# A three-layer decoder block: the cross-attention output product in three parts, and one position table for all heads

### Which function is being tuned?

```python
x = layernorm(x + self_attention(x))          # 16 heads of 16 channels, causal, rotary factors by head
# cross-attention, 16 heads of 64 channels
q, k, v = x @ Wq + bq, ctx @ Wk + bk, ctx @ Wv + bv
logits = einsum('bhqd,bhkd->bhqk', q, k) / sqrt(64) + causal + slopes[h] * (i - j)
concat = softmax(logits) @ v                  # 256 tokens x 1024 channels
x = layernorm(x + concat @ Wo + bo)
x = layernorm(x + int8_matmul(quantise(x), weight_q) + bias)
```

### What was edited?

The o2 product becomes three float32r products of high and low parts. `wo` is split once at the start (high part on ScalarE, low part on VectorE). `y2` is split in every batch on GpSimd, one copy and one subtraction for each of the eight pairs of heads; TensorE waits for these. The o2 steps go from 4-7 to 5-8, and norm, scales and division go one step later each, with the quantisation left at step 13. The 16 position slices become one table `rel_mask`; the slope is given as the scale of the same instruction, and `wq` and `bq` are scaled by head at the start. The freed table memory had also been scratch of the setup; the scratch moves, and the 15 later loads are now issued only when the first setup work on VectorE is done.

```diff
-    (0, "q0", -1), (1, "k0", -1), (2, "q1", -1), (3, "k1", -1), (7, "o2", -2), (8, "v0", -1),
+    (0, "q0", -1), (1, "k0", -1), (2, "q1", -1), (3, "k1", -1), (8, "o2", -2), (8, "v0", -1),
...
-O2_STEPS = (4, 5, 6, 7)
+O2_STEPS = (5, 6, 7, 8)
...
-        alibi = sb("alibi", [P, H, T])
+        rel_mask = sb("rel_mask", [P, T])
...
-        y2T = sb("y2T", [P, H // 2, T])
+        y2 = sb("y2", [P, H // 2, T])
+        y2T_hl = [sb(f"y2T_{n}", [P, H // 2, T], f32r) for n in "hl"]
...
+                if loaded is loaded_rest:
+                    sp.wait_ge(setup_dve, FIRST_SETUP)
                 for dst, src in loads:
                     sp.dma_start(dst, src).then_inc(loaded, 16)
...
+            def split_pair(i, b, p):
+                t = H + 2 * p + 1
+                use, _, _ = out_use(i, t if p < 5 else t - STEPS)
+                n = H * b + 2 * p
+                wait_alone(pool, out_taken, use + 1)
+                if p == 0:
+                    if there(b - 1):
+                        wait_done(pool, i, "o2")
+                nc.gpsimd.tensor_copy(y2T_hl[0][:, p], y2[:, p]).then_inc(y2_split, 1)
+                pool.wait_ge(y2_split, n + 1)
+                nc.gpsimd.tensor_tensor(y2T_hl[1][:, p], y2[:, p], y2T_hl[0][:, p].bitcast(f32), ALU.subtract
+                                        ).then_inc(y2_split, 1)
...
+                    for p in range(5, H // 2):
+                        split_pair(i, b, p)
                     deviation(1, b)
...
+                    for p in range(2):
+                        split_pair(i, i - 1, p)
                 if there(i):
                     deviation(0, i)
+                if there(i - 1):
+                    for p in range(2, 5):
+                        split_pair(i, i - 1, p)
...
-                for h in range(H):
-                    nc.vector.scalar_tensor_tensor(alibi[:, h], rel, 8.0 * slopes[h], mask2,
-                                                   ALU.mult, ALU.add).then_inc(setup_dve, 1)
-                dve.wait_ge(loaded_rest, 16 * REST_LOADS)
+                dve.wait_ge(loaded_rest, 16 * REST_LOADS)
+                for h in range(H):
+                    of_head = wq_raw[:, :, h * D2:(h + 1) * D2]
+                    nc.vector.tensor_scalar(of_head, of_head, float(q_scales[h]), None, ALU.mult).then_inc(setup_dve, 1)
+                nc.vector.tensor_tensor(bq_c[:], bq_c[:], q_scale[:], ALU.mult).then_inc(setup_dve, 1)
...
-                                in1=(mask1 if kind == 1 else alibi[:, h])[:, T - (hi - lo):T],
-                                scale=-0.25 if kind == 1 else -0.125, scalar=BIG, op0=ALU.add, op1=ALU.min,
+                                in1=(mask1 if kind == 1 else rel_mask)[:, T - (hi - lo):T],
+                                scale=-0.25 if kind == 1 else -slopes[h], scalar=BIG, op0=ALU.add, op1=ALU.min,
...
-                        if t == 8:
+                        if t == 9:
                             wait_taken(dve, i, "o2")
                             norm_statistics(1, b)
-                        if t == 9:
+                        if t == 10:
                             norm_moments(1, b)
-                        if t == 10:
+                        if t == 11:
                             norm_apply(1, b, x2)
-                        if t == 11:
+                        if t == 12:
                             row_scales(b)
-                        if t == 12:
+                        if t == 13:
                             divide(b)
-                        if t == 13:
                             quantise(b)
...
-                for k in range(half * chunks, (half + 1) * chunks):
-                    done = nc.tensor.matmul(proj_bank[bank_n][:, q * C:(q + 1) * C], y2T[:, k, q * P:(q + 1) * P],
-                                            wo_s[:, k], start=(k == 0), stop=(k == N2 // P - 1))
+                steps = [(k, w, s) for k in range(half * chunks, (half + 1) * chunks) for w, s in PRODUCTS]
+                for n, (k, w, s) in enumerate(steps):
+                    done = nc.tensor.matmul(proj_bank[bank_n][:, q * C:(q + 1) * C],
+                                            y2T_hl[s][:, k, q * P:(q + 1) * P], wo_hl[w][:, k],
+                                            start=(half == 0 and n == 0), stop=(half == 1 and n == len(steps) - 1))
```

More of the change, by code:

```diff
@@ L155, in units_at, with q_scales_of @@
     return [what for step, what, _ in units_of(i) if step == t]
+def q_scales_of():
+    start = 2 ** (-2 ** (-(np.log2(H) - 3)))
+    return (1 / (8 * np.float32(start * start ** np.arange(H)).astype(np.float64))).astype(np.float32)
 def wait(engine, sem, value):
@@ L165, in build @@
 def build(nc, x, ctx_in, w_attn, bqk, bqk_swapped, bv1, w_proj, b_proj, wq, bq, wk, bk, wv, bv, wo, bo,
-          wf, wf_scale, bf, ident_in, rel_in, mask_in, rope_in, rope_col_in, out):
+          wf, wf_scale, bf, ident_in, rel_in, mask_in, q_scale_in, rope_in, rope_col_in, out):
     f32, f32r, bf16, i8 = mybir.dt.float32, mybir.dt.float32r, mybir.dt.bfloat16, mybir.dt.int8
@@ L173, in build @@
     slopes = [float(np.float32(start * start ** h)) for h in range(H)]
+    q_scales = q_scales_of()
     with ExitStack() as stack:
@@ L201, in build @@
         bv_c = sb("bv_c", [P, N2 // P])
-        wo_s = sb("wo_s", [P, N2 // P, C])
+        wo_hl = [sb(f"wo_{n}", [P, N2 // P, C], f32r) for n in "hl"]
+        q_scale = sb("q_scale", [P, N2 // P])
         bo_b = sb("bo_b", [P, C])
@@ L231, in build @@
         v2 = sb("v2", [P, QT, N2])
-        y2T = sb("y2T", [P, H // 2, T])
[L234 to L238, removed]
+        y2 = sb("y2", [P, H // 2, T])
+        y2T_hl = [sb(f"y2T_{n}", [P, H // 2, T], f32r) for n in "hl"]
+        w1r = y2[:, 0:4].rearrange("p (k n) t -> p k (n t)", k=KC)
+        rope_t = y2[:, 4:8].rearrange("p (k n) t -> p k (n t)", k=KC)
+        wo_raw = y2
         wq_raw, wk_raw = (a[:].rearrange("p (k n) t -> p k (n t)", k=KC) for a in (q2, k2))
@@ L261, in build @@
         probsT = sb("probsT", [P, 6, SC])
+        w1 = probsT[:, 0:4].rearrange("p s c -> p (s c)").rearrange("p (k n) -> p k n", k=KC)
+        rope = probsT[:, 4:6].rearrange("p s c -> p (s c)")[:, 0:2 * C].rearrange("p (n c) -> p n c", n=2)
         sums = sb("sums", [P, 2, H, QT])
@@ L317, in build @@
         out_taken = sem("out_taken")
+        y2_split = sem("y2_split")
         proj_full = [sem(f"proj_full{n}") for n in range(2)]
         proj_taken = [sem(f"proj_taken{n}") for n in range(2)]
-        FIRST_LOADS, TABLE_LOADS, REST_LOADS = 5, 3, 14
+        FIRST_LOADS, TABLE_LOADS, REST_LOADS = 5, 2, 15
         ROTATED = 2
@@ L328, in build @@
         FIRST_SETUP = LOW_PARTS + 3
-        SETUP = FIRST_SETUP + H + 2 + 3 + 2
+        SCALED = FIRST_SETUP + H + 1
+        SETUP = SCALED + 2 + 4 + 2
         STACK_LOADS = 2 * SLOTS
@@ L356, in wait_taken, with wait_done @@
             wait_alone(engine, proj_taken[n], before + 1)
+        def wait_done(engine, i, what, back=0):
+            n, before = bank_use(i, what, back)
+            wait_alone(engine, proj_full[n], before + 1)
         def tiles(ap):
@@ L367, in _ @@
                 (loaded_first, ((w1, tiles(w_attn)), (rope, rope_in.partition_broadcast(P)))),
-                (tables_loaded, ((rel, rel_in), (mask2, mask_in[1]), (mask1[:], mask_in[0]))),
+                (tables_loaded, ((rel_mask[:], rel_in), (mask1[:], mask_in))),
                 (loaded_rest, (
@@ L372, in _ @@
                     (wf_w[:], tiles(wf)), (wk_raw, tiles(wk)), (wv_raw[:], tiles(wv)), (wq_raw, tiles(wq)),
-                    (wp[:], tiles(w_proj)), (wo_s[:], tiles(wo)), (ws_b[:], wf_scale.partition_broadcast(P)),
-                    (bf_b[:], bf.partition_broadcast(P)),
-                )),
-            ):
+                    (wp[:], tiles(w_proj)), (ws_b[:], wf_scale.partition_broadcast(P)),
+                    (bf_b[:], bf.partition_broadcast(P)), (q_scale[:], q_scale_in), (wo_raw[:], tiles(wo)),
+                )),
+            ):
+                if loaded is loaded_rest:
+                    sp.wait_ge(setup_dve, FIRST_SETUP)
                 for dst, src in loads:
@@ L489, in rest_of_setup @@
                 act.wait_ge(loaded_rest, 16 * REST_LOADS)
-                for (high, _), raw in ((wk_hl, wk_raw), (wv_hl, wv_raw[:]), (wq_hl, wq_raw)):
+                for (high, _), raw in ((wk_hl, wk_raw), (wv_hl, wv_raw[:]), (wo_hl, wo_raw[:]), (wq_hl, wq_raw)):
+                    if high is wq_hl[0]:
+                        act.wait_ge(setup_dve, SCALED)
                     nc.scalar.copy(high[:], raw).then_inc(setup_act, 1)
@@ L617, in rest_of_setup @@
                 dve.wait_ge(tables_loaded, 16 * TABLE_LOADS)
-                dve.wait_ge(setup_dve, FIRST_SETUP)
+                dve.wait_ge(loaded_rest, 16 * REST_LOADS)
                 for h in range(H):
-                    nc.vector.scalar_tensor_tensor(alibi[:, h], rel, 8.0 * slopes[h], mask2,
```

(40 more changed lines are left out.)

### Where does the old version spend its time?

One profiled execution on the slowest core, in us unless ns is written; L12 is line 12 of the kernel. 1 busy time (PEld: TensorE's weight loads), 2 busy tenths in 40 slices (PEclk: granted clock), 3 DMA queues, 4 the chain that ended last, 5 costly groups with the idle time before them and its releaser, 6 DMA issues.

```text
span 1281.8 us, 30394 instructions
## 1 busy us (share of the span) xinstructions
PE 1217.0 (95%) x8920; PEld 926.0 (72%) x8920; DVE 847.3 (66%) x3450; ACT 832.1 (65%) x2952; POOL 184.2 (14%) x214
## 2 busy tenths in 40 slices
PE   4578999999999999999999999999999999999995
PEld 3366786877778687777868777786877778686763
DVE  5526676666767666676766667676666767667464
ACT  4548676666767666676766767576676757666461
POOL 1021011020201102020120202012020211201011
PEclk9789999999999999999999999999999999999997
DMA  8460606052060704206070420607043060600000
GB/s 253 51 91 14 80 2 99 2 66 35 25 74 0 98 1 64 36 18 81 0 98 1 60 40 13 87 0 98 1 56 43 13 87 0 90 1 10 2 9 9
DMA packets 95445, 57.94 MB, mean 45 GB/s; under 512 B 5872, under 2 KB 94192, under 8 KB 95344
## 3 DMA queue, kind: packets, MB, share of 16 engines
q1 hardware_dynamic: 94912, 56.92, 30.3%
q10 hardware_dynamic: 432, 0.01, 0.0%
HBM read 40.13 MB, written 16.78 MB: 44 GB/s over the span
## 4 chain that ended last, share of the span: by engine, by line
PE 85%; DVE 7%; issue 3%; DMA 2%; ACT 2%; SPq 1%; POOL 1%; DVEq 0%; POOLq 0%
PE score_bank L949 19%; PE proj_bank L835 15%; PE probsT_bank L957 14%; PE out_bank L987 11%; PE proj_bank L927 9%; PE proj_bank L843 8%; PE out_bank L999 4%; PE proj_bank L850 3%; DVE masked L722 2%; DMA k_st<-parts_dram 2%; PE proj_bank L827 1%; DVE probsT L732 1%; SPq L405 1%; DVE xT_l L663 1%; ACT probs L554 1%
## 5 line engine op out<-in xcount | busy, mean ns | idle before, releaser
L554 ACT ACTIVATE probs<-masked,neg_max 128x128 f32<-128x128 f32 (+1 forms) x1024 | 458.5, 450 | 354.0 <-DVE neg_max L722 349.3
L732 DVE COPY probsT<-probsT_bank 128x384 f32<-128x384 f32 x512 | 283.2, 553 | 19.1 <-issue 10.5
L722 DVE CUSTOM_DVE_ANT_0 masked<-score_bank,alibi 128x128 f32<-128x128 f32 (+1 forms) x512 | 161.9, 354 | 182.7 <-PE score_bank L949 181.9
L957 PE MATMUL probsT_bank<-ident,probs 128*128 128x128 f32 x1536 | 269.5, 284 | 4.8 <-ACT probs L554 4.6
L722 DVE CUSTOM_DVE_ANT_0 masked<-score_bank,mask 128x128 f32<-128x128 f32 (+1 forms) x512 | 161.0, 352 | 131.3 <-PE score_bank L949 127.6
L957 PEld LDWEIGHTS probsT_bank<-ident,probs 128*128 128x128 f32 x1536 | 172.0, 141 | 93.0 <-issue 83.3
L949 PE MATMUL score_bank<-k,q 64*128 64x128 f32 (+1 forms) x1024 | 234.5, 350 | 0.0
L554 ACT ACTIVATION_READ_ACCUMULATOR probs<-masked,neg_max 128x1 f32 x1024 | 193.6, 189 | 0.0
L949 PEld LDWEIGHTS score_bank<-k,q 64*128 64x128 f32 x1024 | 131.9, 186 | 49.4 <-issue 33.8
L987 PE MATMUL out_bank<-probsT,v 128*32 128x256 f32 (+3 forms) x2048 | 166.3, 335 | 0.6 <-DVE probsT L732 0.6
L987 PEld LDWEIGHTS out_bank<-probsT,v 128*32 128x32 f32 (+1 forms) x2048 | 88.8, 122 | 62.5 <-issue 29.3
(11 more groups left out here) (111 smaller groups left out, 1996.5 us busy)
## 6 DMA issues: line engine op xcount, KB each, us to landing
parts_dram<-parts SPq DMA_DIRECT2D x32, 384.0 KB, 3.3
q_st<-parts_dram SPq DMA_DIRECT2D x96, 128.0 KB, 5.6
k_st<-parts_dram SPq DMA_DIRECT2D x96, 128.0 KB, 9.9
x_in<-in_x SPq DMA_DIRECT2D x16, 256.0 KB, 2.8
c_in<-in_ctx SPq DMA_DIRECT2D x16, 256.0 KB, 3.1
out<-y_out SPq DMA_DIRECT2D x16, 256.0 KB, 10.5
k<-in_wk SPq DMA_DIRECT2D x1, 1024.0 KB, 7.4
v<-in_wv SPq DMA_DIRECT2D x1, 1024.0 KB, 9.5
```

The source lines that it names most:

```text
L554: done = nc.scalar.activation(probs[:, t % 2, lo:hi], masked[:, t % 2, lo:hi], ACT.Exp, bias=neg_max[:, t % 2, q:q + 1], scale=-1.0, accum ...
L722: done = nc.vector.tensor_tensor_reduce(out=masked[:, t % 2, lo:hi], in0=score_bank[t % 2][:, lo:hi], in1=(mask1 if kind == 1 else alibi[: ...
L732: nc.vector.tensor_copy(probsT[:, copy_slot(t - 2)], probsT_bank[t % 2][:, 0:SC]).then_inc(turned_copied, 1)
L957: done = nc.tensor.transpose(probsT_bank[s][:, c * P:(c + 1) * P], probs[:, s, c * P:(c + 1) * P], ident[:])
```

### What were the times without the change?

| what | value |
|---|---|
| median of 3 runs (lowest to highest) | 1285.64 us (1283.61 to 1287.83) |
| profiled execution, span | 1281.8 us |
| PE (TensorE) busy | 1217.0 us, 95% |
| PE busy between 160 and 1180 us | 1016.79 of 1020 us, granted clock 1.00 |
| DVE (VectorE), ACT (ScalarE), POOL (GpSimd) busy | 847.3, 832.1, 184.2 us |
| share of the chain that ended last | PE 85%, DVE 7% |
| o2 matmuls (L927), busy | 512 records, 121.5 us |
| PE idle before the first product on `xT` (L835), all batches | 14.7 us, ended by DVE `xT_l` |
| at the start: PE busy from 32 to 42 us | none |
| at the start: last store of `parts` issued; setup on DVE ends; first scores | 26.16; 33.96; 43.56 us |

### What did the forecast say?

TensorE was taken to bound the loop, busy 1016.79 of 1020 us. From 1285.6 us, minus 21 (products), minus 4 (xT's low part), plus 5 (start), plus 2 (tail) gave 1268 us, range 1256 to 1283.

### Faster or slower?

Change in run time: +0.24%.

The changed kernel took 1287.70 us (median of 20 runs, 1286.22 to 1291.16) against 1285.38 us before (20 runs): ratio 1.0024, 95% interval 1.0016 to 1.0031. It is 0.24% slower, 20 us away from the 1268 us forecast. Among the 20 runs of the changed kernel the five slowest (1289.82 to 1291.16 us) had a mean granted TensorE clock of 0.978 to 0.980 and the five fastest (1286.22 to 1286.99 us) one of 0.984 or 0.985, so part of so small a difference may be the clock. The profiled execution's span went from 1281.8 to 1284.5 us.

The account below looks back on a forecast made before the run.

Parts of the forecast that it names:

- The price of the products: TensorE's o2 pieces: four per batch go from 6.92 to 5.60 us, 21 us less over 16 batches.
- The o2 step that came one later covers the last split: GpSimd's split of the last pair, about 1.2 us, is close to TensorE's need but costs no wait.
- The later steps let VectorE make xT's low part before the row scales; 4 us gained: TensorE waits 14.7 us in all for xT's low part; making it earlier on VectorE gains 4 us.
- The start: Later loads begin at 14.1 us, land near 30 us; stores, stack loads and first scores move by about 5 us.
- The tail: At the kernel's end, the last split costs about 2 us.
- The way to slower that I named: Per batch, TensorE stands 1.2 us for last split, GpSimd traffic slows VectorE 1 us: about 1305 us; slower chance 0.08.

Follow-up runs that it names:

- the complete kernel with all three edits: Changed kernel with all later loads but wo's issued early, norm steps back at 8 to 13, o2 pieces reordered, start once per bank: 1261.31 us, ratio 0.9816.

### Why the prediction failed

**The main cause.** The saving on TensorE was real (1.26 us where the four pieces of a batch run in one go, about 20 us over 16 batches), but the change also made two new waits in every batch, 0.54 us for GpSimd's last split and 0.68 us for VectorE's row scales, which now stand ahead of maxima that TensorE needs, and a start 6 to 7 us later. I had forecast 1268 us: the first wait at nothing, the moved steps of VectorE at a gain of 4 us in all and the start at 5 us more; the two waits, 17.1 us over the fourteen bodies of the loop, are most of the 20 us that it missed. With all three taken away and all 48 products and 16 GpSimd operations of a batch kept, the kernel took 1261.31 us, against 1287.70 us as changed and 1285.38 us before.

**The price of the products: right.** I took four pieces from 6.92 to 5.60 us. Near the end both kernels run all four pieces in one go, with nothing to wait for. Chain of waits before:

```profile
1206.15 6.91 PE proj_bank L927 x32
```

and after:

```profile
1210.47 5.65 PE proj_bank L975 x48
```

6.91 - 5.65 = 1.26 us, or 20 us over 16 batches. In the loop, with the split no longer waited for, the stretch around the pieces got 1.12 us shorter (11.80 to 10.68 us, below). The Trainium skill, "FP8 and Floating Point Precision", section TensorE Precision Notes, counts true FP32 as four passes of the array; an estimate from that is 0.75 of the time for three products instead of four. The trace gives 5.65 / 6.91 = 0.82, and the measurement decides.

**"The o2 step that came one later covers the last split": this failed.** I compared step numbers and not times. A split is 1.13 us long and starts only when VectorE has written the last pair, and VectorE does that behind its maxima and copies of the same step. The step by which o2 came later is one in which TensorE has only a head's scores and turned probabilities to do: from k1, the projection ahead of o2, to the first o2 product it takes 2.43 us in place of 2.00, so the step bought 0.43 us. TensorE's timeline after, around the end of the first o2 piece:

```profile
616.93 0.49 PE L1006 MATMUL probsT_bank<-ident,probs 128*128 128x128 f32 x3
617.18 0.36 PE L975 MATMUL proj_bank<-wo_h,y2T_h 128*128 128x256 f32 x1
...
618.68 0.34 PE L998 MATMUL score_bank<-k_st,q_st 96*128 96x128 bf16 x2
618.86 0.49 PE L1006 MATMUL probsT_bank<-ident,probs 128*128 128x128 f32 x3
619.66 0.38 PE L975 MATMUL proj_bank<-wo_h,y2T_h 128*128 128x256 f32 x1 [0.31 <-POOL y2T_l L463]
```

In this batch VectorE began to write the last pair of `y` at 617.82, GpSimd was through with the split at 619.62, and the second o2 piece began at 619.66. Ahead of the first piece, which waits for nothing, 0.25 us pass from the turned probabilities (616.93) to the first product (617.18); the second, whose turned probabilities started at 618.86, would so have begun at 619.11. From k1 to v0 (units of the UNITS list, like qq and kk below; first product to first product, mean of the same bodies) a batch takes 11.80 us before, 11.22 after, and 10.68 with the pieces reordered so that the split is needed one step later: the wait is 11.22 - 10.68 = 0.54 us. The run with the reordering alone took 1281.15 us; its output lacks a part of the o2 sum, but the complete kernel with all three edits has the same 10.68 us. The idle column shows only 5.3 us of it for all batches, since matmul records overlap and their ends are modelled; starts, not gaps, gave the size.

**"The later steps let VectorE make xT's low part before the row scales; 4 us gained": the order was right, the gain was not.** TensorE's idle time before the products on xT, where `xT_l` ended it, went from 14.7 us to 13.5 us, and from v0 to qq a batch won 0.15 us (10.22 to 10.07). Even that is not the order's: with the norm steps put back, and the row scales ahead of `xT_l` again, the stretch takes 10.06 us. What was moved from ahead of `xT_l` to behind it had to be paid there. VectorE's timeline before:

```profile
630.62 0.68 DVE L663 TENSOR_TENSOR xT_l<-proj_bank,xT_h 128x512 fp32r<-128x512 f32 x1
631.22 0.61 DVE L704 TENSOR_SCALAR y_out<-x,x_inv 128x256 f32<-128x256 f32 x2
...
632.77 0.72 DVE L710 TENSOR_SCALAR y_out<-y_out 128x512 f32<-128x512 f32 x1
633.52 1.41 DVE L712 TENSOR_SCALAR xq<-y_out 128x512 bf16<-128x512 f32 x1
634.85 0.28 DVE L722 CUSTOM_DVE_ANT_0 masked<-score_bank,mask 128x128 f32<-128x128 f32 x1
```

and after:

```profile
635.34 0.68 DVE L709 TENSOR_TENSOR xT_l<-proj_bank,xT_h 128x512 fp32r<-128x512 f32 x1
635.94 0.68 DVE L739 TENSOR_REDUCE amax<-x 128x2 f32<-128x512 f32 x1
...
638.13 0.61 DVE L750 TENSOR_SCALAR y_out<-x,x_inv 128x256 f32<-128x256 f32 x2
638.78 0.43 DVE L756 TENSOR_SCALAR y_out<-y_out 128x512 f32<-128x512 f32 x1
639.24 1.39 DVE L758 TENSOR_SCALAR xq<-y_out 128x512 bf16<-128x512 f32 x1
640.55 0.28 DVE L768 CUSTOM_DVE_ANT_0 masked<-score_bank,mask 128x128 f32<-128x128 f32 x1
```

The row scales (`amax`, 0.68 us, and two short operations) now stand behind `xT_l`, and the maxima of step 14 start 5.21 us after `xT_l` started, not 4.23. ScalarE needs them for its exponentials, and only after those does it empty the bank of q3, which the product kk writes next: ScalarE's q at 642.47, kk at 643.07. From the turn of xq to kk a batch takes 2.16 us, not 1.48. With the five norm and quantisation steps put back alone this is 1.48 again and the kernel took 1278.19 us. I had not asked who waits for the maxima behind the quantisation.

**The start: the mechanism right, the size short.** I put it at 5 us. The first scores came 7.50 us later, and 5.98 us of that are left at the first o2 body. I had the later loads landing near 30 us; the work that waits for the last of them started at 35.03. The first store of `parts`, issued behind all of them on the same queue, took 12.30 us on the chain, from 23.68 to 35.98 us, and the stack loads wait for it. With 14 of the 15 loads issued at once, the first scores came at 43.50 us and the kernel took 1280.36 us. The scaling and the split of `wo` cost nothing there, as I had said: VectorE's setup ended at 47.31 us, ahead of the first scores at 51.06. Only the load of `wo` had a reason to wait.

**The tail: right in kind.** The last body gained 0.40 us in place of 1.26; if its products saved as much as elsewhere, its splits cost 0.86 us, and I had said 2; from the end of o2 on both tails take 17.0 us.

**The way to slower that I named.** Its first half, TensorE standing for the last split, came true at 0.54 us rather than 1.2 us. Its second half, GpSimd's traffic slowing VectorE's chain behind o2 by 1 us, did not. Groups of VectorE before,

```profile
L732 DVE COPY probsT<-probsT_bank 128x384 f32<-128x384 f32 x512 | 283.2, 553 | 19.1 <-issue 10.5 <-PE out_bank L987 5.7 <-PE probsT_bank L957 2.8
L722 DVE CUSTOM_DVE_ANT_0 masked<-score_bank,alibi 128x256 f32<-128x256 f32 x256 | 107.6, 420 | 0.0
```

and after:

```profile
L778 DVE COPY probsT<-probsT_bank 128x384 f32<-128x384 f32 x512 | 282.8, 552 | 3.1 <-PE probsT_bank L1006 3.1
...
L768 DVE CUSTOM_DVE_ANT_0 masked<-score_bank,rel_mask 128x256 f32<-128x256 f32 x256 | 107.3, 419 | 0.1
```

553 and 552 ns, 420 and 419 ns. A few operations that read only SBUF did get slower (last section), but with every split kept and the three waits taken away the period came to 73.83 us, 1.26 us under the 75.09 us of the kernel before: as much as the products save. The second pair also shows that the position table changes nothing, as I had said.

**The sum.** In the fourteen bodies of the loop the pieces give 14 x 1.26 = 17.6 us and only 1.66 us arrived: the two waits took 14 x (0.54 + 0.68) = 17.1 us, and small gains elsewhere, not traced further, gave about 1 us back. The last two bodies gained 1.23 + 0.40 us. Against 5.98 us of the start that is 5.98 - 1.66 - 1.63 = 2.7 us, the difference of the two spans.

### What carries over to other kernels?

When a stage is made shorter by giving another engine work ahead of it, price the chain up to the first product in times and not in steps: the producer's write, the new operations, then the consumer. When steps on an engine with slack are moved, look for who waits at the far side of them; VectorE was 66% busy here, and still the steps moved behind `xT_l`, by the timelines one reduction with its two short followers, cost TensorE 0.68 us in every batch. And a wait added for one reuse of memory belongs to that one transfer, not to a whole list of loads on a queue that others share.

### What did the runs show of the hardware?

GpSimd's 146 us of added work left VectorE's common operations within 1 ns (553 and 552 ns, 420 and 419 ns). The Trainium skill, "SBUF — State Buffer", section SBUF: two separate sides, says that VectorE and GpSimd share one pair of ports as an exclusive lock, against GpSimd for VectorE operations in a two-port mode or with two SBUF inputs. Both of these read from PSUM and neither has two SBUF inputs, so the trace agrees with it. Operations that read only SBUF did change. The norm's `x` went from 417 to 439 ns, 1.4 us over its 64 calls: the 48 calls that met no GpSimd operation took 405 ns on average, those beside the subtraction `y2T_l` up to 508. The loop's addition of two SBUF operands went further, before and after:

```profile
L778 DVE TENSOR_TENSOR ln_t<-ln_t,x 128x512 f32<-128x512 f32 x16 | 17.4, 1085 | 0.0
```

```profile
L825 DVE TENSOR_TENSOR ln_t<-ln_t,x 128x512 f32<-128x512 f32 x16 | 20.2, 1261 | 0.0
```

Three of its 16 calls met no GpSimd operation and took 679 to 692 ns in either kernel; the other 13 met GpSimd's `qk` and took 1177 ns on average before and 1394 after. In all 13, in both kernels, the addition ended 0.55 us after the end of `qk`, whether it had started 0.53 to 0.60 us after the start of `qk` (before) or 0.25 to 0.37 us (after); so it waited for `qk`. With the norm steps put back and every split kept the mean is 1086 ns again: what counted was when the two met, not how much GpSimd had to do.

The gains in the loop did not interfere: 0.66 and 0.51 us of period singly, 1.17 us together. In a chain that goes along one engine, each stop of that engine was an account of its own.

With two sums open in one PSUM bank, the first did not survive the `start` of the second: with each token half opening its own sum the output was incomplete, and with `start` given only on the bank's first product it was complete, at 1261.67 and 1261.31 us.
